# Attention output kept on the feature rows, with each head's sum repeated on its 16 rows

### Which function is being tuned?

```python
q = (x @ Wq).reshape(B, N, HEADS, hd).transpose(0, 2, 1, 3)
k = (context @ Wk).reshape(B, M, HEADS, hd).transpose(0, 2, 1, 3)
v = (context @ Wv).reshape(B, M, HEADS, hd).transpose(0, 2, 1, 3)
scores = jnp.einsum('bhid,bhjd->bhij', q, k) * scale
scores = jnp.where(context_mask[:, None, None, :], scores, max_neg)
attn = jax.nn.softmax(scores, axis=-1)
out = jnp.einsum('bhij,bhjd->bhid', attn, v)
out = out.transpose(0, 2, 1, 3).reshape(B, N, DIM)
return out @ Wo
...
x = x + _L0_xattn_ref(_layernorm(x, axis=-1), ctx_768, mask_BxS2_bf1, ...)
x = x + _L0_ffn_ref(_layernorm(x, axis=-1), ...)
```

### What was edited?

Values of a head pair are laid out on 32 rows so that two heads, accumulated into one PSUM region, fill those rows with features of both (`vals`, the odd head shifted by 16). A second set of weights, `sums`, holds the mask in the same places, so that a second pass of the same matmuls puts each head's sum on all 16 of its feature rows. Attend's 16 matmuls of a step become 32. The division is a reciprocal and a product over 128 x 256 elements, and its result `attT` is the projection's operand. The router's logits, which shared the wait of the removed transposes, get a semaphore of their own, and VectorE's two copies of them stand behind the statistics of x.

```diff
@@ tiles
-        o_s = part("A", 4, P)
+        attT = part("A", 2, D)
-        rsum = sb("rsum", [P, H])
-        attT = sb("attT", [P, KT, P])
+        sums = sb("sums", [P, B, 2, VS])
@@ TensorE
             def attend(batch, slot):
-                for n in range(4):
-                    for c in range(4):
-                        half, j, e = n // 2, 2 * (n % 2) + c // 2, c % 2
-                        i = mm(ps[row_group(c), G0, cut(n * P, P)], vals[0:M, batch, 4 * n + c, :],
-                               probT[slot][0:M, j, cut((2 * half + e) * P, P)], start=True, stop=True)
+                for half in range(KT):
+                    for kind in range(2):
+                        for e in range(2):
+                            for j in range(RG):
+                                weights = sums[0:M, batch, e, :] if kind else vals[0:M, batch, half * HH + 2 * j + e, :]
+                                i = mm(ps[row_group(j), G0, cut(kind * D + half * P, P)], weights,
+                                       probT[slot][0:M, j, cut((2 * half + e) * P, P)], start=e == 0, stop=e == 1)
                 i.then_inc(pe_o, 1)
...
-                if has(-2):
-                    pe.wait_ge(dv_norm, tile(-2) + 1)
-                    if grouped(tile(-1)):
-                        pe.wait_ge(dv_rt, tile(-1) // GROUP - 1)
-                        nc.tensor.transpose(ps[:, banks(tile(0))[0], cut(D, P)], logits_T, ident_s)
-                    transpose_rows(ps[:, banks(tile(0))[0], 0:D], att[:]).then_inc(pe_ot, 1)
+                if grouped(tile(-1)):
+                    pe.wait_ge(dv_rt, tile(-1) // GROUP - 1)
+                    nc.tensor.transpose(ps[:, banks(tile(0))[0], cut(D, P)], logits_T, ident_s).then_inc(pe_lg, 1)
...
-                if has(-1):
-                    pe.wait_ge(ac_o, tile(-1) + 1)
-                    for n in range(4):
-                        i = nc.tensor.transpose(ps[:, G0, cut(n * P, P)], o_s[:, n, :], ident_s)
-                    i.then_inc(pe_back, 1)
...
-                        last = mm(ps[:, banks(tile(0))[2], 0:D], attT[:, k, :], wo_s[:, k, :], start=k == 0, stop=k == KT - 1)
+                        last = mm(ps[:, banks(tile(0))[2], 0:D], attT[:, s % 2, cut(k * P, P)], wo_s[:, k, :], start=k == 0, stop=k == KT - 1)
@@ ScalarE
-                if has(-1):
-                    ac.wait_ge(pe_o, tile(-1) + 1)
-                    copy(o_s[:].rearrange("p n t -> p (n t)"), ps[:, G0, :]).then_inc(ac_o, 1)
@@ VectorE, lay_values
-                V.tensor_scalar(vals[0:M, b, :, 0:HD], ps[0:M, S0 + 2, 0:D].rearrange("k (h c) -> k h c", h=H),
-                                keep_v[0:M, b:b + 1], None, ALU.mult)
-                V.tensor_copy(vals[0:M, b, :, HD], keep_v[0:M, b:b + 1].to_broadcast([M, H])).then_inc(dv_vals, 1)
+                for e in range(2):
+                    V.tensor_scalar(vals[0:M, b, :, :].rearrange("k (g e) n -> k e g n", e=2)[:, e, :, cut(e * HD, HD)],
+                                    ps[0:M, S0 + 2, 0:D].rearrange("k (g e c) -> k e g c", e=2, c=HD)[:, e], keep_v[0:M, b:b + 1], None, ALU.mult)
+                    i = V.tensor_copy(sums[0:M, b, e, cut(e * HD, HD)], keep_v[0:M, b:b + 1].to_broadcast([M, HD]))
+                i.then_inc(dv_vals, 1)
@@ VectorE, step
-                if has(-2):
-                    dv.wait_ge(pe_ot, tile(-2) + 1)
-                    if grouped(tile(0)):
-                        V.tensor_copy(logits_T, ps[:, banks(tile(0))[0], cut(D, P)]).then_inc(dv_rt, 1)
-                    if grouped(tile(-1)):
-                        V.tensor_copy(logits[:, cut(tile(-1) - 2 * GROUP, GROUP), :],
-                                      ps[:, banks(tile(0))[0], cut(D, P)].rearrange("p (t e) -> p t e", t=GROUP)[:, :, 0:E]).then_inc(dv_lg, 1)
-                    V.tensor_copy(attT[:].rearrange("p k n -> p (k n)"), ps[:, banks(tile(0))[0], 0:D]).then_inc(dv_ont, 1)
                 if has(3):
...
                     norm_stats(xa[:, (s + 3) % UNROLL, :], stat1[:, (s + 1) % 2, :], mv1[:, (s + 1) % 2, :], dv_bn1, dv_ag1, n)
+                if grouped(tile(0)) or grouped(tile(-1)):
+                    dv.wait_ge(pe_lg, 2 * (tile(0) // GROUP - 2) + 1 + grouped(tile(-1)))
+                    if grouped(tile(0)):
+                        V.tensor_copy(logits_T, ps[:, banks(tile(0))[0], cut(D, P)]).then_inc(dv_rt, 1)
+                    if grouped(tile(-1)):
+                        V.tensor_copy(logits[:, cut(tile(-1) - 2 * GROUP, GROUP), :],
+                                      ps[:, banks(tile(0))[0], cut(D, P)].rearrange("p (t e) -> p t e", t=GROUP)[:, :, 0:E]).then_inc(dv_lg, 1)
                 if has(-1):
-                    heads = ps[:, G0, :].rearrange("p (h c) -> p h c", h=H)
-                    dv.wait_ge(pe_back, tile(-1) + 1)
+                    dv.wait_ge(pe_o, tile(-1) + 1)
...
-                    V.reciprocal(rsum[:], heads[:, :, HD]).then_inc(dv_rc, 1)
+                    V.reciprocal(att[:], ps[:, G0, cut(D, D)]).then_inc(dv_rc, 1)
                     dv.wait_ge(dv_rc, tile(-1) + 1)
-                    V.tensor_tensor(att[:].rearrange("p (h c) -> p h c", h=H), heads[:, :, 0:HD],
-                                    bc(rsum[:], 2, HD), ALU.mult).then_inc(dv_norm, 1)
+                    V.tensor_tensor(attT[:, (s + 1) % 2, :], ps[:, G0, 0:D], att[:], ALU.mult).then_inc(dv_norm, 1)
```

More of the change, by code:

```diff
@@ L217, in program @@
         ac_xn, ac_xn2, po_whi, po_wlo = (sem(n) for n in ("ac_xn", "ac_xn2", "po_whi", "po_wlo"))
[L218 to L221, removed]
+        pe_rows, pe_qp, pe_lg, pe_wo, pe_r = (sem(n) for n in ("pe_rows", "pe_qp", "pe_lg", "pe_wo", "pe_r"))
+        pe_s, pe_top, pe_st, pe_o = (sem(n) for n in ("pe_s", "pe_top", "pe_st", "pe_o"))
+        ac_rows, ac_top, ac_exp = (sem(n) for n in ("ac_rows", "ac_top", "ac_exp"))
+        dv_max, dv_hi, dv_top, dv_qt = (sem(n) for n in ("dv_max", "dv_hi", "dv_top", "dv_qt"))
         dv_rc, dv_norm, dv_x1, dv_l, dv_wide, dv_rt, dv_lg = (sem(n) for n in ("dv_rc", "dv_norm", "dv_x1", "dv_l", "dv_wide", "dv_rt", "dv_lg"))
@@ L411, in _ @@
             po.memset(top[:].bitcast(F32), 0.0)
+            po.memset(sums[:], 0.0)
             po.memset(vals[:], 0.0).then_inc(po_clear, 1)
@@ L549, in route_group @@
                     for t in range(GROUP):
-                        mm(ps[row_group(t), banks(0)[0], cut(D, P)], wr_wide[:, k, :], xn2T[:, t, k, :], start=k == 0, stop=k == KT - 1)
+                        i = mm(ps[row_group(t), banks(0)[0], cut(D, P)], wr_wide[:, k, :], xn2T[:, t, k, :], start=k == 0, stop=k == KT - 1)
+                return i
             def transpose_rows(dst, src):
@@ L563, in step @@
                         pe.wait_ge(dv_norm, tile(-2) + 1)
-                    if has(-3):
-                        pe.wait_ge(dv_ont, tile(-3) + 1)
+                    if grouped(tile(-1)) or grouped(tile(-2)):
+                        pe.wait_ge(dv_rt if grouped(tile(-1)) else dv_lg, tile(-1) // GROUP - 1)
                     if has(0):
@@ L589, in step @@
                 if has(-2):
-                    pe.wait_ge(dv_norm, tile(-2) + 1)
                     if has(1):
                         pe.wait_ge(dv_max, 4 * tile(1) + 2)
-                    elif has(-3):
-                        pe.wait_ge(dv_ont, tile(-3) + 1)
                     if grouped(tile(0)):
@@ L598, in step @@
                             pe.wait_ge(dv_wide, 1)
-                        route_group()
+                        route_group().then_inc(pe_lg, 1)
                 if has(2) or has(-LX):
@@ L637, in step @@
                 if has(-2):
-                    pe.wait_ge(dv_ont, tile(-2) + 1)
+                    pe.wait_ge(dv_norm, tile(-2) + 1)
                     if tile(-2) == 0:
@@ L697, in _ @@
             pe.wait_ge(po_wlo, TILES)
+            pe.wait_ge(dv_rt, TILES // GROUP - 1)
             gate_up(0, 0, (0,))
```

### What does the profiler show before the change?

The page is one execution under the profiler, slowest core; times in us unless marked ns, Lnnn a source line. Parts: engine busy times, 40 slices in busy tenths (PEclk is TensorE's granted clock), DMA queues, the critical chain, the costliest instruction groups (busy, mean ns, idle before and its releaser), DMA issues.

```text
span 1200.3 us, 29985 instructions
## 1 busy us (share of the span) xinstructions
PE 1146.8 (96%) x11602; PEld 1106.7 (92%) x11603; DVE 581.1 (48%) x1285; ACT 455.1 (38%) x810; POOL 361.0 (30%) x473
## 2 busy tenths in 40 slices
PE   5999999989999999999999999999999999999995
PEld 3788788779999999999999999999999999999995
DVE  5576667647443333354336354543445346433342
ACT  1567666644223223342224343423243224223221
POOL 1244444320577000013322323223223223223222
PEclk8999999999999999999999999999999999999998
DMA  5133333341523110114213332412114211112111
GB/s 206 50 99 103 95 103 95 103 172 54 148 38 53 53 49 30 52 36 140 35 22 80 93 107 52 125 33 35 25 27 136 26 31 31 28 29 35 22 31 18
DMA packets 66730, 81.00 MB, mean 67 GB/s; under 512 B 18137, under 2 KB 60633, under 8 KB 65625
## 3 DMA queue, kind: packets, MB, share of 16 engines
q1 hardware_dynamic: 48976, 41.13, 12.0%
q0 software_dynamic: 16160, 19.22, 10.1%
q10 hardware_dynamic: 1528, 19.75, 4.2%
HBM read 53.26 MB, written 27.03 MB: 67 GB/s over the span
## 4 chain that ended last, share of the span: by engine, by line
PE 86%; DVE 6%; issue 3%; DMA 2%; ACT 1%; POOL 0%; POOLq 0%; ACTq 0%; DVEq 0%
PE ps L688 48%; PE ps L674 24%; PE ps L535 2%; PE ps L519 2%; PE ps L511 2%; PE ps L554 2%; DVE stat L947 2%; PE ps L660 1%; DVE att L995 1%; DVE qT L1006 1%; PE ps L526 1%; PE ps L542 1%; DMA out_rows<-arena,rows_s 1%; DVE mv L950 1%; DMA routes<-in_ctx_w 1%
## 5 line engine op out<-in xcount | busy, mean ns | idle before, releaser
L688 PE MATMUL ps<-xT_hi,w_hi 128*128 128x256 f32 x1664 | 472.1, 284 | 2.1 <-DVE arena L1042 2.1
L688 PE MATMUL ps<-xT_hi,w_lo 128*128 128x256 f32 x1664 | 471.6, 283 | 0.0
L688 PE MATMUL ps<-xT_lo,w_hi 128*128 128x256 f32 x1664 | 471.6, 283 | 0.0
L805 ACT ACTIVATE arena<-ps 128x512 f32<-128x512 f32 x208 | 124.1, 597 | 537.3 <-PE ps L688 537.2
L688 PEld LDWEIGHTS ps<-xT_hi,w_hi 128*128 128x128 f32 x1664 | 320.2, 192 | 2.4 <-issue 2.2
L688 PEld LDWEIGHTS ps<-xT_lo,w_hi 128*128 128x128 f32 x1664 | 320.2, 192 | 0.1
L688 PEld LDWEIGHTS ps<-xT_hi,w_lo 128*128 128x128 f32 x1664 | 320.1, 192 | 0.0
L1042 DVE TENSOR_TENSOR arena<-arena,ps 128x512 f32<-128x512 f32 x208 | 142.8, 687 | 332.0 <-PE ps L688 328.4
L452 POOL DMA_INDIRECT out_rows<-arena,rows_s x74 | 121.3, 1639 | 432.2 <-DVE rows_s L1065 386.8
L674 PE MATMUL ps<-w_hi,hid_hi 128*128 128x256 f32 x832 | 240.5, 289 | 0.2 <-issue 0.2
L674 PE MATMUL ps<-w_lo,hid_hi 128*128 128x256 f32 x832 | 237.3, 285 | 0.0
(11 more groups left out here) (145 smaller groups left out, 1079.0 us busy)
## 6 DMA issues: line engine op xcount, KB each, us to landing
raw<-in_experts ACTq DMA_DIRECT2D x6, 3072.0 KB, 10.8
arena<-in_x SPq DMA_DIRECT2D x64, 128.0 KB, 3.3
raw<-in_experts SPq DMA_DIRECT2D x2, 3072.0 KB, 10.1
x_d<-x SPq DMA_DIRECT2D x32, 128.0 KB, 3.7
xn_d<-xn SPq DMA_DIRECT2D x32, 128.0 KB, 2.8
xT_d<-both_T SPq DMA_DIRECT2D x32, 128.0 KB, 2.1
arena<-xT_d SPq DMA_DIRECT2D x16, 256.0 KB
arena<-x_d SPq DMA_DIRECT2D x16, 256.0 KB, 2.9
```

Source lines behind the costliest of these rows:

```text
L688: i = mm(ps[:, bank, cut(f * BLK, BLK)], w[par][:, cut(o, P)], a[:, k, :], start=k == 0 and n == 0, stop=k == KT - 1 and n == 2)
L805: nc.scalar.activation(gate[:, p % 2, :], ps[:, GATE + p % 2, :], ACT.Silu).then_inc(b_silu[p], 1)
```

### How fast was the old version?

| | us |
|---|---|
| median of 3 runs | 1200.32 (1198.01 to 1205.62) |
| the profiled execution's own time | 1202.05 |
| its span in the trace | 1200.3 |
| TensorE matmul busy, whole span | 1146.8 |
| VectorE busy, whole span | 581.1 |
| ScalarE busy, whole span | 455.1 |
| 60 to 210 us (attention): 150 us of which TensorE matmul busy | 141.4 |
| the same 150 us: VectorE busy | 105.3 |

### What was expected?

The prediction took the attention loop through TensorE and VectorE as the bound: attend's 1.0 us a step plus some 0.3 us in router steps, about 1.1 us over 32 steps, 35 us, giving 1234 us, range 1220 to 1244.

### Faster or slower?

Slower: a run takes 2.3% more time than it did.

The changed kernel takes 1229.28 us (median of 4 runs, 1226.24 to 1231.24) against 1200.48 us beside it: a ratio of 1.023, 95% interval 1.0209 to 1.0251. It is 28.8 us slower.

The account below looks back on a forecast made before the run.

Parts of the forecast that it names:

- the largest term: Attention stage, attend: 16 more matmuls of the same width cost about 0.9 to 1.0 us more a step, on the loop.
- The price of the division: VectorE in the attention stage: the reciprocal, at 7.7 ns a column, takes about 2.08 us for 256 columns.
- the division eats what the shorter path gave: Attention step, attend's end to next score: 2.08 us reciprocal plus 1.49 us after it make 3.57 us, as before.
- The router's copies: VectorE, two of every four attention steps: copies ahead of the division wait for matmuls behind attend, adding some 0.3 us.
- The other side of the forecast: Attention stage: reciprocal takes 0.42 us, 1.91 us follow attend, TensorE bounds the step; near 1197 us, no separate chance given.
- later stages stay: Stages after attention: their time does not change; the whole loss of about 35 us falls in the attention stage.

### Why was the prediction right, with two terms that were off?

The prediction said 1234 us in a range of 1220 to 1244; 1229.28 us was measured. The direction and the largest term were right. That the number came so close is in part luck: the sum put about 35 us into the attention stage, where the trace shows 25.2 us. The medians differ by 28.8 us, so 3.6 us of that difference stand outside the stage in which the prediction had put all of it.

**Main cause.** Attend's second pass, which makes each head's sum on 16 rows, is 32 more matmul instructions a step, and it lies on both chains that lead to the next step's first matmuls, score: VectorE's, through the division, the product and the copy of the query, and TensorE's own. On the chain of waits attend went from 1.01 to 1.88 us. With that pass taken out, and the wide reciprocal kept, the kernel took 1207.35 us: 21.9 of the 28.8 us came back. The prediction had 0.9 to 1.0 us for it; 0.87 us was measured. What then stays of the loss is the wide division's, for VectorE's own list of work sets an ordinary step (one without the router's work), at 6.74 us in place of 6.53. The prediction's sum had no such limit and would have given about 6.53. The Trainium skill (TensorE: Matmul & The Clock Gate, Why this matters for your kernels) states that matmuls with few output rows, placed in distinct column groups, run concurrently. The trace agrees: attend's 64 instructions, 273 to 276 ns long in their rows, took 1.88 us together, 0.03 us each, where the query's eight, of as many columns but on all 128 output rows, took 1.16 us, 0.145 us each. But packed or not, twice as many took 1.9 times as long.

**The price of the division was mis-sized.** The prediction put the 256-column reciprocal at 2.08 us, from 229 ns for 16 columns and 352 ns for 32. It took 1.754 us. From 32 to 256 columns that is (1754 - 352) / 224 = 6.26 ns a column, and from 16 it is (1754 - 229) / 240 = 6.35 ns, not 7.7. Two short operations were too close together to draw a slope from: the 16-column one took 229 to 253 ns on average in different kernels, which alone moves that slope between 7.7 and 6.2 ns. The Trainium skill (VectorE: DVE Perf Modes, First, the fixed hardware budget) describes the reciprocal as an iterated divide with a repeat count of 8. Read as eight cycles a column at the 0.96 GHz of the page's Specifications, an estimate from it is 8.3 ns a column and 2.1 us for 256. The trace does not bear this estimate out, and the measurement decides: 6.26 ns.

**That the division eats what the shorter path gave** was right in kind and too strict in size. From attend's end to the next score the prediction had 3.57 us, as before; in the trace of the changed kernel it was 139.03 - 135.72 = 3.31 us, and the 1.49 us that the prediction put behind the reciprocal came out as such. So an ordinary step grew by 0.62 to 0.74 us instead of about 1.0, some 10 us less in 32 steps, about as much as lies between the 35 us of the sum and the 25.2 us of the trace.

**TensorE's own chain was left out of the forecast's sum.** The prediction summed only the loop through VectorE. The removed transposes had been running while ScalarE copied the transposed rows; without them TensorE stands idle 0.58 us for that copy, and its chain (score, attend, transposes, copy, query, projection) also comes to 7.15 us. The number did not suffer, since both chains end within 0.03 us of each other, and that too was luck; any advice drawn from the prediction would have suffered. With the reciprocal cut to 16 columns the kernel still took 1220.22 us, only 9.1 us less, and with the output projection moved into TensorE's gap 1227.78 us, nothing that can be told from noise; with both of these it took 1208.95 us, 20.3 us less. With attend's second pass left out and the reciprocal cut it took 1193.03 us, 36.3 us less.

**The router's copies** were put at 0.3 us in two of every four steps. In the traces the first of them grew from 7.17 to 7.90 us, no more than an ordinary step, and the second from 6.73 to 7.90 us, about 0.5 us more than one: the 0.6 us of the two together was about right, and all of it lies in the second. Moving the copies behind VectorE's product took these steps from 7.90 to 7.62 and 7.45 us.

**The other side of the forecast**, a wide reciprocal as fast as other 256-column operations (0.42 us) with a time near 1197 us, named the wrong way out. It had TensorE bound the step with about as much work as before; but with a 0.25 us reciprocal the kernel is still 1.8% slower than before, because TensorE's chain, with attend's second pass and the uncovered wait for ScalarE's copy, takes 7.27 us a step.

**That later stages stay** holds to within 2 us: 25.2 of the 27.2 us of span are there when the first shared matmul starts. From there to the end the spans are 954.5 us before and 956.5 us after. The six other kernels, none of which is changed behind the attention stage, take 953.2 to 956.1 us there, so the 2 us are hardly more than what this part varies by. Some of it may be the clock, which is not shown: where the shared blocks begin, TensorE is busy for 6.94 of 10 us in both kernels, and the mean granted clock is 0.72 from 279 to 289 us and 0.94 in the next 10 us, a mixture of its levels of 2.4 and 1.2 GHz; the same place before (254 to 264 us and the next 10) shows 0.83 and 1.00.

### What carries over to other kernels?

Before pricing a removed operation, ask what ran in its shadow: here the transposes cost little because they filled TensorE's wait for a ScalarE copy, and taking them out left the wait. Where two chains end a loop together, cutting one alone understates its price; cut both, or first what lies on both. Repeating a sum on every row to save a transpose turned a division of 16 columns into one of 256 here, and a reciprocal of 256 columns took 1.75 us where a copy or product of as many took some 0.4 us.

### What did the runs show of the hardware that was not expected?

A reciprocal of fp32 on VectorE costs some 6.3 ns for each further column (352 ns at 32 columns read from SBUF, 1754 ns at 256 read from PSUM), while a product of 256 columns takes 0.42 us in all. The 16-column one was seen at 229 to 253 ns on average in different kernels, too loose a figure to draw a slope from, together with one of 32 columns.

Two passes of attend take 1.88 us on the chain and one takes 1.01 us, though each instruction's row shows some 275 ns in either; here the length of a group of packed matmuls follows their number, about 0.03 us for each instruction, not the time of one.
